# An upper-row lang gram with one turned corner, and quarter loads of V and O in an eight-core graph kernel

## The edit

The lang gram is summed whole over the upper rows (high by high, high by low, low by high) and over the lower right corner; the lower left corner is the turned upper right one, brought in by one transpose. The doubled copy of the lang z is no longer made, and the constants that stood for a half go from 2.0 to 1.0. The grav gram stays as it was. The first halves of V and O of layer 1 are loaded as four quarters, adj and the first x are started ahead of them, and the second x later than before. ORDER has other sequences on all engines.

```diff
     "load": """
-        W0M0 W0A a0X W1M0 b0X W2M0 W2M1 W0M1 W1M1 W3M0 W3M1 W4M0 W5LX0 W4M1 W5M0 W5M1 W5LX1 ...
+        W0A a0X W0Q0 W1Q0 W0M1 W0Q1 W1Q1 W2M0 W2M1 W1M1 W3M0 W3M1 b0X W4M0 W4M1 W5M0 W5M1 W5LX0 ...
     "pe": """
-        W0WU W0MR W0TA W3PF1 W3PF2 W3PF0 a0QA a0AH0 a0AH1 W3PR0 a0QK W3PR1 W3PR2 W1MR W3PR3 ...
+        W0WU W0MR W0TA W3PF0 W3PF2 W3PF1 W3PS1 W3PS2 W3PS0 a0QA a0AH0 a0AH1 W3PR0 a0QK W3PR1 W3PR2 ...
...
+            def load_quarter(s, j, m, quarter):
+                name = list(staging)[m]
+                landed = vo1_quarter_or_vo3_stored if quarter else vo1_quarter_landed
+                sp.dma_start(staging[name][0][:, quarter, :],
+                             matrices[name][quarter * P:(quarter + 1) * P, :]).then_inc(landed, 16)
...
-            def gram(which):                      # before: both grams
-                    for et in range(DT):
-                        pe.matmul(to[:, C + P:2 * C], u[s][0][:, et, P:C], u[s][0][:, et, P:C], start=et == 0, ...)
-                    pe.wait_ge(zlo_done[s], zlo_done.at(j, 4 * li + k))
-                    for et in range(DT):
-                        pe.matmul(to[:, 0:C], u[s][0][:, et, 0:P], once_and_twice(s, hi, et), ...)
-                    for nt in range(CT):
-                        for et in range(DT):
-                            mm = pe.matmul(to[:, nt * C:(nt + 1) * C], u2[s][:, et, nt * P:(nt + 1) * P],
-                                           u[s][1][:, et, :], ...)
+            def lang_gram(s, j, layer, n):
+                for et in range(DT):
+                    pe.matmul(to[:, C + P:2 * C], hi[:, et, P:C], hi[:, et, P:C], start=et == 0, ...)
+                for et in range(DT):
+                    pe.matmul(to[:, 0:C], hi[:, et, 0:P], hi[:, et, :], start=False, ...)
+                pe.wait_ge(zlo_done[s], zlo_done.at(j, 4 * li + 4))
+                for left, right in ((hi, lo), (lo, hi)):
+                    for et in range(DT):
+                        pe.matmul(to[:, 0:C], left[:, et, 0:P], right[:, et, :], start=False, ...)
+                for left, right in ((hi, lo), (lo, hi)):
+                    for et in range(DT):
+                        mm = pe.matmul(to[:, C + P:2 * C], left[:, et, P:C], right[:, et, P:C], start=False, ...)
+                mm.then_inc(gl_ps[s], 1)
...
+            def turn_lang_corner(s, j, layer, n):     # before: four transposes, nt and mt over 0, 1
+                pe.wait_ge(al_done[s], al_done.at(j, layer // 2 + 1))
+                pe.matmul(bank[s][3][:, C:C + P], Al[s][:, 0, P:C], ident[:], is_transpose=True,
+                          start=False, stop=True, skip_group_check=True).then_inc(lsum_ps[s], 1)
...
-            def first_halves(s, j, k, dt):
-                pe.wait_ge(vo1_half_landed, 16 * 2)
-                product_part("vo1", dt, range(DT // 2))
+            def first_quarters(s, j, k, dt):
+                pe.wait_ge(vo1_quarter_landed, 16 * 2)
+                product_part("vo1", dt, [0])
+            def second_quarters(s, j, k, dt):
+                pe.wait_ge(vo1_quarter_or_vo3_stored, 16 * 2)
+                product_part("vo1", dt, [1])
...
             def project_lo(which): ...
-                    z2 = z2g if which == "grav" else z2l
-                    dve.tensor_scalar(z2[s][:, 2 * half:2 * half + 2, :], z[s][0][:, 2 * half:2 * half + 2, :], 2.0, None,
-                                      ALU.mult).then_inc(zlo_done[s], 1)
+                    if which == "grav":
+                        lo_made = dve.tensor_scalar(z2g[s][...], z[s][0][...], 2.0, None, ALU.mult)
+                    lo_made.then_inc(zlo_done[s], 1)
```

More of the change, by code:

```diff
@@ L43 @@
     "load": """
-        W0M0 W0A a0X W1M0 b0X W2M0 W2M1 W0M1 W1M1 W3M0 W3M1 W4M0 W5LX0 W4M1 W5M0 W5M1 W5LX1 W5LX2 W5LX3 W6LX0
-        W6LX1 W6LX2 A0X W4VO0 W4VO1 W6LX3 W4LX0 W4LX1 W4LX2 W4LX3 W3BC W0B B0X W5LS0 W5LS1 W5LS2 W5LS3 W6LS0
-        W6LS1 W6LS2 W6LS3 W4LS0 W4LS1 W4LS2 W4LS3""",
+        W0A a0X W0Q0 W1Q0 W0M1 W0Q1 W1Q1 W2M0 W2M1 W1M1 W3M0 W3M1 b0X W4M0 W4M1 W5M0 W5M1 W5LX0 W5LX1 W5LX2
+        W5LX3 W6LX0 W6LX1 W0B W6LX2 W6LX3 A0X W4VO0 W4VO1 W4LX0 W4LX1 W4LX2 W4LX3 W3BC B0X W5LS0 W5LS1 W5LS2
@@ L47 @@
+        W5LS3 W6LS0 W6LS1 W6LS2 W6LS3 W4LS0 W4LS1 W4LS2 W4LS3""",
     "pe": """
[L48 to L56, removed]
@@ L73 @@
-    "dve": """
[L74 to L90, removed]
@@ new lines @@
+        W0WU W0MR W0TA W3PF0 W3PF2 W3PF1 W3PS1 W3PS2 W3PS0 a0QA a0AH0 a0AH1 W3PR0 a0QK W3PR1 W3PR2 W1MR W3PR3
+        a0AT0 W4PR0 W2MR a0AT1 a0AT2 a0AT3 W4PR1 a0OT W4PR2 W4PR3 a1T b0QA b0AH0 b0AH1 a1G0 b0QK a1G1 a1L0
+        b0AT0 b0AT1 b0AT2 b0AT3 b0OT a1L1 a1GG a1GL a1TG a1V0 a1TL a1RL a1V1 b1T b1G0 a1KT a1V2 a1V3 b1G1 a1Y0
+        a1Y1 b1L0 b1L1 b1GG b1GL b1TG b1V0 b1TL b1RL b1V1 a2S A0QA b1KT b1V2 b1V3 A0AH0 b1Y0 b1Y1 A0AH1 B0QA
+        a3T B0AH0 A0QK B0AH1 b2S a3G0 a3G1 a3L0 a3L1 a3GG a3GL B0QK b3T a3TG a3V0 a3TL a3RL a3V1 b3G0 b3G1
@@ new lines @@
+        b3L0 b3L1 b3GG a3KT b3GL b3TG a3V2 a3V3 b3V0 b3TL b3RL a3Y0 a3Y1 b3V1 b3KT b3V2 b3V3 A0AT0 A0AT1 A0AT2
+        A0AT3 b3Y0 b3Y1 A0OT B0AT0 B0AT1 B0AT2 B0AT3 A1T B0OT A1G0 A1G1 A1L0 A1L1 A1GG A1GL A1TG A1V0 B1T A1TL
+        A1RL A1V1 B1G0 B1G1 A1KT A1V2 A1V3 B1L0 A1Y0 A1Y1 B1L1 B1GG B1GL B1TG B1V0 B1TL B1RL A2S B1V1 B1KT
+        B1V2 B1V3 B1Y0 A3T B1Y1 A3G0 A3G1 A3L0 B2S A3L1 A3GG A3GL B3T A3TG A3V0 A3TL B3G0 A3RL B3G1 B3L0 B3L1
+        B3GG B3GL B3TG B3V0 B3TL A3V1 B3RL B3V1 A3KT A3V2 A3V3 B3KT B3V2 B3V3 A3Y0 A3Y1 B3Y0 B3Y1""",
@@ new lines @@
+    "act": """
+        W0C W0AD a0H0 a0N0 a0H1 a0N1 a0QK a0AH0 a0AH1 W3CO0 a0UV W3CO1 a0EV0 a0EV1 a0EH0 W3CO2 W3CO3 a0EV2
+        a0EH1 W1HI0 W1HI1 a0EV3 W2HI0 a0EH2 a0EH3 W2HI1 b0H0 b0N0 b0H1 b0N1 a0OM0 a0OM1 a0AT0 a0AT1 W3HI0 W0EX
+        W4CO0 W4CO1 W4CO2 a1N0 a1N1 W4CO3 a1T0 a1T1 b0QK W0SH b0AH0 b0AH1 W3HI1 b0UV b0EV0 b0EV1 b0EH0 b0EV2
+        b0EH1 b0EV3 b0EH2 a1G0 a1G1 b0EH3 b0OM0 b0OM1 a1L0 b0AT0 b0AT1 a1L1 A0H0 A0N0 A0H1 a1CG a1CL a1EG b1N0
+        A0N1 b1N1 b1T0 b1T1 a1KL a1V0 a1KT a1V1 W5HI0 W5HI1 b1G0 B0H0 b1G1 B0N0 B0H1 B0N1 W5HI2 W5HI3 b1L0
+        a2H0 b1L1 a2N0 a2H1 a2N1 b1CG b1CL b1EG b1KL b1V0 A0QK b1KT b1V1 W6HI0 W6HI1 a3N0 a3N1 A0AH0 A0AH1
+        W6HI2 a3T0 W6HI3 B0QK b2H0 b2N0 b2H1 b2N1 A0UV a3T1 A0EV0 W4HI0 A0EV1 W4HI1 B0AH0 B0AH1 W4HI2 W4HI3
+        a3G0 a3G1 a3L0 b3N0 b3N1 a3L1 a3CG a3CL b3T0 B0UV B0EV0 b3T1 A0EH0 B0EV1 A0EV2 A0EH1 a3EG a3KL B0EH0
+        b3G0 B0EV2 b3G1 A0EV3 b3L0 b3L1 b3CG B0EH1 b3CL b3EG a3V0 A0EH2 a3KT a3V1 b3KL b3V0 A0EH3 B0EV3 b3KT
+        B0EH2 B0EH3 a3ST b3V1 A0OM0 A0OM1 A0AT0 A0AT1 b3ST A1N0 A1N1 B0OM0 B0OM1 A1T0 A1T1 B0AT0 B0AT1 A1G0
+        A1G1 A1L0 B1N0 A1L1 A1CG A1CL B1N1 B1T0 B1T1 A1EG A1KL A1V0 B1G0 A1KT A1V1 B1G1 B1L0 B1L1 A2H0 A2N0
+        B1CG B1CL A2H1 A2N1 B1EG B1KL B1V0 B1KT B1V1 A3N0 A3N1 A3T0 A3T1 B2H0 A3G0 B2N0 B2H1 B2N1 A3G1 A3L0
+        A3L1 B3N0 B3N1 A3CG B3T0 B3T1 A3CL B3G0 A3EG B3G1 B3L0 B3L1 A3KL B3CG B3CL B3EG B3KL B3V0 A3V0 A3KT
+        A3V1 B3KT B3V1 A3ST B3ST""",
@@ new lines @@
+    "dve": """
+        W0MF W0SC a0BS0 a0BS1 a0ST W0AD a0H0 a0H1 W1MX0 W1MX1 a0QM a0AH0 a0AH1 a0Q W2MX0 W2MX1 W1MF b0BS0 W1SC
+        a0E0 b0BS1 a0E1 W3MX0 W3MX1 W2MF W5MX0 W5MX1 a0E2 b0ST a0E3 W5MX2 a0E4 W5MX3 W1LO0 a0RS W1LO1 a0OM0
+        a0OM1 W6MX0 W6MX1 W2SC a0X0 a0X1 a1BS0 a1BS1 b0H0 a1ST W2LO0 b0H1 W2LO1 W6MX2 A0BS0 A0BS1 A0ST a1T0
+        a1T1 W3LO0 b0QM b0AH0 b0AH1 W3LO1 b0Q W6MX3 W4MX0 W1FA b0E0 b0E1 b0E2 b0E3 W4MX1 b0E4 a1G0 b0RS b0OM0
+        b0OM1 W4MX2 a1G1 a1L0 W4MX3 b0X0 b1BS0 W3MF a1L1 b0X1 a1DG b1BS1 b1ST a1DL a1RW a1RL a1BG b1T0 b1T1
+        a1K a1V0 W3SC B0BS0 a1KT B0BS1 B0ST a1V1 A0H0 A0H1 W5LO0 W5LO1 a1Y0 a1Y1 a2BS0 a2BS1 a2ST b1G0 b1G1
+        b1L0 W5LO2 W5LO3 b1L1 b1DG a2H0 a2H1 b1DL B0H0 B0H1 b1RW b1RL b1BG b1K a2S0 A0QM a2S1 a3BS0 a3BS1 b1V0
+        b1KT b1V1 a3ST W6LO0 W6LO1 b1Y0 b1Y1 b2BS0 b2BS1 b2ST A0AH0 A0AH1 W6LO2 A0Q W6LO3 b2H0 b2H1 b2S0 b2S1
+        B0QM a3T0 a3T1 W4LO0 W4LO1 b3BS0 b3BS1 b3ST B0AH0 B0AH1 W3FA a3G0 a3G1 W4LO2 a3L0 a3L1 W4LO3 a3DG B0Q
+        a3DL a3RW b3T0 b3T1 A0E0 A0E1 a3RL B0E0 a3BG a3K b3G0 b3G1 b3L0 A0E2 B0E1 b3L1 b3DG b3DL B0E2 a3V0
+        a3KT a3V1 b3RW b3RL b3BG b3K a3Y0 a3Y1 A0E3 A0E4 B0E3 b3V0 b3KT b3V1 A0RS A0OM0 A0OM1 b3Y0 b3Y1 A0X0
+        A0X1 A1BS0 A1BS1 A1ST B0E4 B0RS B0OM0 B0OM1 A1T0 A1T1 B0X0 B0X1 A1G0 B1BS0 A1G1 B1BS1 B1ST A1L0 A1L1
+        A1DG A1DL B1T0 A1RW B1T1 A1RL A1BG A1K A1V0 A1KT A1V1 B1G0 B1G1 B1L0 A1Y0 A1Y1 A2BS0 A2BS1 A2ST B1L1
+        B1DG A2H0 B1DL A2H1 B1RW B1RL B1BG A2S0 B1K A2S1 A3BS0 A3BS1 A3ST B1V0 B1KT B1V1 A3T0 A3T1 B1Y0 B1Y1
+        B2BS0 B2BS1 B2ST B2H0 A3G0 B2H1 A3G1 B2S0 B2S1 B3BS0 B3BS1 A3L0 B3ST A3L1 A3DG A3DL B3T0 B3T1 B3G0
+        A3RW A3RL A3BG B3G1 B3L0 B3L1 B3DG B3DL A3K B3RW B3RL B3BG B3K A3V0 A3KT A3V1 B3V0 B3KT B3V1 A3Y0 A3Y1
+        B3Y0 B3Y1""",
@@ L91 @@
     "pool": """
-        W0CO a0ST b0ST W0OF W0SQ W0SL a1ST A0ST b1ST a1DL B0ST a2ST b1DL a2AB0 a2AB1 a3ST b2ST b2AB0 b2AB1
```

(99 more changed lines are left out.)

17 lines of the change are left out of this document (1 added, 16 removed).

## What the kernel has to compute

```python
h = relu(layernorm(x));  x = x + graph_attention(h, wq, wk, adj, bm)       # layer 0
h = relu(layernorm(x));  x = x + mixed_kernel(h, adj, weights_1)           # layer 1
h = relu(layernorm(x));  x = x + einsum('bnf,nm->bmf', h, adj * adj) + b   # layer 2
h = relu(layernorm(x));  x = x + mixed_kernel(h, adj, weights_3)           # layer 3

def mixed_kernel(h, adj, ...):
    z_l, z_g, v = h @ W_lang.T, h @ W_grav.T, h @ W_V.T
    zn = z_l / max(norm(z_l), EPS)
    A_l = max(zn @ zn.T, 0) * not_eye                  # the lang gram, 256 x 256 of each sample
    d2 = max(sq + sq.T - 2 * z_g @ z_g.T, 0)           # the grav gram
    A_g = exp(-d2 / (2 * sigma**2)) * not_eye
    K = w_l * rows_to_one(A_l * adj) + (1 - w_l) * rows_to_one(A_g * adj)
    return (K @ v) @ W_O.T
```

## Baseline

| | before |
|---|---|
| median of 3 runs (lowest, highest) | 306.28 us (304.6, 343.65) |
| the profiled execution, its own time | 307.0 us |
| its span on the slowest core (all cores 296.9 to 305.3) | 305.3 us |
| PE busy, share of the span | 283.5 us, 93% |
| DVE busy | 228.4 us, 75% |
| ACT busy | 163.4 us, 54% |
| chain that ended last | PE 49%, DVE 29%, issue 6%, DMA 6%, ACT 4% |

### One profiled run, no edit

One profiled execution on the slowest core, in us unless ns is written; L12 is line 12 of the kernel. 1 busy time (PEld: TensorE's weight loads), 2 busy tenths in 40 slices (PEclk: granted clock), 3 DMA queues, 4 the chain that ended last, 5 costly groups with the idle time before them and its releaser, 6 DMA issues.

```text
span 305.3 us, 5406 instructions; the slowest of 8 cores (296.9 to 305.3 us)
## 1 busy us (share of the span) xinstructions
PE 283.5 (93%) x2079; PEld 203.2 (67%) x2079; DVE 228.4 (75%) x624; ACT 163.4 (54%) x288; POOL 38.8 (13%) x61
## 2 busy tenths in 40 slices
PE   7499989988899999989999997999999789999995
PEld 6255554877765755658887674988867348788752
DVE  0558999889879889899768798653657856955583
ACT  1229857576468655777756545635425344254450
POOL 1150101100011140231000000110001412410000
PEclk9779999999999999999999999999999999999999
DMA  5998022833232310122000010100000000000003
GB/s 134 315 322 293 4 69 74 273 98 41 14 119 69 105 34 2 69 72 69 3 0 2 0 60 12 71 0 2 0 2 0 2 0 2 0 2 0 3 0 137
DMA packets 10377, 18.89 MB, mean 62 GB/s; under 512 B 1136, under 2 KB 1520, under 8 KB 10352
## 3 DMA queue, kind: packets, MB, share of 16 engines
q1 hardware_dynamic: 9056, 16.45, 18.3%
q10 hardware_dynamic: 1296, 2.10, 1.9%
HBM read 15.41 MB, written 3.15 MB: 61 GB/s over the span
## 4 chain that ended last, share of the span: by engine, by line
PE 49%; DVE 29%; issue 6%; DMA 6%; ACT 4%; POOL 2%; SPq 1%; DVEq 0%; POOLq 0%; ACTq 0%
PE bank_b L663 9%; PE bank_a L663 7%; PE bank_a L736 5%; PE bank_a L549 4%; PE bank_b L736 3%; PE bank_b L813 3%; DMA zz_a<-o 3%; PE bank_b L549 3%; DVE stats_a L1053 2%; DVE part_max L1274 2%; PE bank_a L691 2%; DMA xin_a<-x 2%; DMA late_tile<-late_vo 1%; DVE stats_b L1053 1%; DVE w_lang_l L1333 1%
## 5 line engine op out<-in xcount | busy, mean ns | idle before, releaser
L663 PE MATMUL bank_b<-hT_b,w_grav_h 128*128 128x256 f16 x128 | 22.0, 273 | 0.0
L663 PE MATMUL bank_a<-hT_a,w_lang_h 128*128 128x256 f16 x128 | 21.9, 273 | 0.0
L663 PE MATMUL bank_b<-hT_b,w_lang_h 128*128 128x256 f16 x128 | 21.9, 273 | 0.0
L663 PE MATMUL bank_a<-hT_a,w_grav_h 128*128 128x256 f16 x128 | 21.8, 272 | 0.0
L736 PE MATMUL bank_a<-w_vo_h,hT_a 128*128 128x512 f16 x64 | 21.0, 379 | 0.0
L736 PE MATMUL bank_b<-w_vo_h,hT_b 128*128 128x512 f16 x64 | 21.0, 379 | 0.0
L1381 POOL TENSOR_TENSOR rstd_a<-var_in_a,minus_half 128x2 f32<-128x2 f32 x8 | 6.9, 867 | 94.8 <-DVE var_in_a L1064 94.8
L942 ACT ACTIVATE zz_b<-bank_b 128x512 f16<-128x512 f32 x16 | 9.2, 592 | 17.2 <-PE bank_b L663 17.2
L942 ACT ACTIVATE zz_a<-bank_a 128x512 f16<-128x512 f32 x16 | 9.1, 588 | 13.5 <-PE bank_a L663 13.5
L1147 DVE SCALAR_TENSOR_TENSOR zz_b<-bank_b,zz_b 128x512 f16<-128x512 f32 x16 | 11.0, 686 | 6.6 <-ACT zz_b L942 6.6
L1381 POOL TENSOR_TENSOR rstd_b<-var_in_b,minus_half 128x2 f32<-128x2 f32 x8 | 6.1, 760 | 70.1 <-DVE var_in_b L1064 70.1
(11 more groups left out here) (308 smaller groups left out, 794.1 us busy)
## 6 DMA issues: line engine op xcount, KB each, us to landing
late_tile<-lang SPq DMA_DIRECT2D x8, 256.0 KB, 2.8
late_tile<-grav SPq DMA_DIRECT2D x8, 256.0 KB, 2.7
late_tile<-late_vo SPq DMA_DIRECT2D x8, 256.0 KB, 2.5
xin_a<-x SPq DMA_DIRECT2D x2, 512.0 KB, 7.2
zz_a<-o SPq DMA_DIRECT2D x2, 512.0 KB, 12.2
xin_b<-x SPq DMA_DIRECT2D x2, 512.0 KB, 8.9
E_b<-v SPq DMA_DIRECT2D x2, 512.0 KB, 12.1
E_b<-o SPq DMA_DIRECT2D x2, 512.0 KB, 12.9
```

The lines of the kernel that those rows point to most:

```text
L663: mm = pe.matmul(to, w[a][:, dt, et * P:(et + 1) * P], hT[s][part][:, dt, :], start=part == 0 and b == 0 and e == 0 and n == 0, stop=part ...
```

## Expected

TensorE was taken to bound the kernel where the gram changes (busy 93% of the span, 49% of the chain of waits). The terms +1.0 - 2.0 - 0.7, about -1.7 us on 306.3, gave 304.6 us, between 301.0 and 308.5.

## Measured

New time over old: 1.0068, so slower.

| | before | after |
|---|---|---|
| median of 20 runs each (lowest) | 306.44 us (304.47) | 308.74 us (307.72) |
| ratio after to before, 95% interval | | 1.0068, 1.0045 to 1.0090 |
| span of the slowest core / median core of the profiled run | 305.3 / 299.1 us | 306.2 / 305.0 us |
| PE busy, DVE busy, POOL busy | 283.5, 228.4, 38.8 us | 285.9, 229.2, 42.8 us |
| chain that ended last | PE 49%, DVE 29% | PE 62%, DVE 20% |

The kernel became 0.7% slower by the ratio, 2.1 us (2.3 by the medians); the prediction was 304.6 us, between 301.0 and 308.5. In the nine later runs, and in those of the kernel before beside them, cores often sat at a mean granted clock near 0.90 whatever the kernel, so whole times are given there only for executions with every core above 0.97 ("undisturbed"), and the kernels are compared by their cores with a mean clock of 0.998 or more ("full-clock cores").

The account below looks back on a forecast made before the run.

Parts of the forecast that it names:

- The gram costs TensorE 0.12 us more: TensorE, each of eight lang grams: eight added matmuls 0.46 us, three lost transposes 0.34 us back; about +1 us in all.
- VectorE's 4.8 us of doublings: VectorE, lang z: half of 32 doublings go, 4.8 us; a third to a half counted, -2 us.
- The front: Loads ahead of the first product: 0.5 MB less, 1.5 us, partly lost again behind it; counted as -0.7 us.
- The strongest way to the other side: Late second x and new sequences delay stream b: about 2 us stall, about 309 us; slower by over 2% given 0.05.

## Afterwards

### Why the prediction was wrong

The prediction summed three terms for two edits, the gram and the loads, and gave the new sequences of steps no term. That is the step that failed. **Two things stand behind the measured 2.1 us: the new sequences, which cost a core at full clock 1.9 us, and a stretch of 13 to 15 us at a granted clock of 0.81 on every core, which only that measurement had.** The first is shown by putting the old sequences back; for the second no run shows what brings it.

**First, the sequences.** With the gram and the loads as changed, cores at full clock took 299.8 us (interval 299.5 to 300.2) with the old sequences put back and 301.7 us (301.4 to 302.1) with the new ones. Most of it sits in one place. Each core works on two streams, a and b. With the old sequences 28.4 to 30.1 us passed on such cores between the ends of layer 0 of stream a and of stream b, with the new ones 31.9 us, and about as long with the old loads (31.9) or the old gram (32.0). On average (six cores and nine, two profiles each) that is 2.8 us more; 1.6 us come back ahead of it, because layer 0 of stream a ends earlier, and 0.8 us more are lost behind it.

In this stretch VectorE was busy 27.3 of 28.8 us in the kernel before and 29.9 of 31.9 us in the kernel after. Of the 2.6 us, 1.3 are steps that moved in (the low parts of h_b and half of those of the grav weights, 2.7 us, less two maxima, 1.4 us), and 1.0 is one step that took 2.24 us instead of 1.28 beside a step of GpSimd. The moved steps also hold GpSimd's rstd and shift at 1.66 and 1.23 us instead of 0.72 and 0.20. With four steps moved so that these ran free, the stretch shrank by 0.9 us, but the cores gained only 0.2 us, within the intervals. The rest belongs to the sequences too, but no run split it by step. Over the first 300 us VectorE was busy 225.7 to 225.9 us on full-clock cores with the new gram and the old sequences and 228.6 to 229.1 us with the new ones, nearly the 228.6 us of the kernel before: the time freed by the doublings is used up.

Cores at full clock don't show all of it. While stream a waits for its normalised x, TensorE worked only 2.0 of 4 us on some cores of the kernel after and then ran at half clock for 3.4 us, which makes their stretch 33.2 to 33.7 us. When the kernel after was profiled again these were its two slowest cores, 303.1 and 303.2 us.

**Second, the clock of the first measurement.** Run again, the same kernel had no common stretch at 0.81. Its undisturbed executions took 307.5 us in the median (six, 305.0 to 308.3) instead of 308.74, and its ratio to the kernel before was 1.0006 (0.995 to 1.006) instead of 1.0068. The kernel before took 306.5 us in the later measurements (twelve), as in the first. By these medians about 1 us of the loss goes with the change itself, after what gram and loads give back, and about 1.2 us with the clock; six executions are too few to size either, and the ratio run again doesn't exclude that the change costs the whole kernel nothing. The level, 13/16 of full clock, is that of the peak-current limiter in the Trainium skill (TensorE: Matmul & The Clock Gate, Part 1), which by that page takes a whole die. In the first trace all four cores of die 0 had 15.07 us of it; on die 1 one pair had 13.45 us and the other 13.06. That the change caused it was not shown, and not excluded: the kernel before measured with it took its usual 306.44 us.

Point by point:

- *The gram costs TensorE 0.12 us more, about +1 us in all.* The eight matmuls took 0.45 us, as summed. With the gram alone in the old kernel TensorE was busy 0.5 to 0.6 us more, somewhat less than the term.
- *VectorE's 4.8 us of doublings are worth -2 us.* With the gram alone VectorE's busy time fell by 2.8 us, not 4.8, and nothing of it reached the end: gram and doublings, forecast at -1.0 us together, came to +0.8 us. In the new sequences they came to -1.2 us (302.9 us with the old gram put back, 301.7 without). So what this term is worth hangs on the sequence, which the sum didn't ask.
- *The front gives -0.7 us.* Near: with the old loads put back the cores at full clock took 302.3 us for 301.7. The first product came 1.5 us earlier, as summed (median of the cores 10.9 us before, 9.4 after). What the sum left out is the spread of the cores. Before, the first products started between 9.3 and 12.3 us, two cores ran for 3.4 and 6.8 us at half clock in the front, and layer 0 of stream a ended between 44.6 and 50.0 us. Run again, the kernel after had one such core among the fourteen of two profiles that were not at 0.81, and on the other thirteen layer 0 of stream a ended between 43.1 and 44.9 us. In undisturbed executions the median core took 301.1 us before and 302.8 after, the slowest 304.8 and 305.7: the typical core lost 1.7 us and the kernel 0.9. The loads alone don't do this: with them and the old sequences six of twelve cores still ran for 3.4 us at half clock in the front.
- *The strongest way to the other side: the second x and the new sequences make stream b start late, 2 us of stall stay, 309 us.* That is nearly what happened, by the sequences and not by the second x (with the old loads, the second x early, the 31.9 us stay). It was given a twentieth for over 2% and the range stopped at 308.5; it should have been a term of the sum.

The 307.5 us of the later executions lie inside the range of 301.0 to 308.5, but by luck: the gain of 1.7 us that the range was drawn around did not come.

The starting point was also a slip: the 305.3 us of the page before are those of a core that ran for 6.8 us at half clock in the front. Five of its eight cores took 297 to 300 us. The chain that the prediction read, with a first product at 12.3 us, was that late core's.

### What to carry to other kernels

When a change replaces the sequence of steps, lay out the busiest stretch of both versions and count which steps moved into it: here 2.6 us more of VectorE's busy time and one held chain of small steps weighed more than the arithmetic that was saved. Read every core before pricing anything: the time is the slowest core's, and here an edit slowed the median core by 1.7 us and the slowest by 0.9, because fewer cores started late. And keep the granted clock beside every comparison of a few tenths of a per cent.
